# The low half of one query projection and of one key projection is taken ahead of the low parts of the probabilities

### Which function is being tuned?

```python
kv_in = jnp.concatenate((x, lat), axis=-2)          # 750 context rows + 224 latents, width 512
q = jnp.einsum('bld,ed->ble', lat, Wq)
k, v = jnp.split(jnp.einsum('bld,ed->ble', kv_in, Wkv), 2, axis=-1)
logits = jnp.einsum('bhqd,bhkd->bhqk', q * attn_scale, k * attn_scale)
w = jax.nn.softmax(logits, axis=-1)
out = jnp.einsum('bhqk,bhkd->bhqd', w, v)
...
x = x + jnp.einsum('ble,de->bld', out, Wo)
x = x + ffn(layernorm(x))
```

### Which lines change?

The string of VectorE gets a third field in front. Its words are done after the maxima of the step and before the low parts of the step before. It is empty in all steps but two: in step 7 of a batch `Q4` stands there, and in step 8 `K51`, which also goes ahead of `O1`. The order in which the banks are released stays as it was.

```diff
 DVE_ORDER = (
...
-    "Q4 X20+ V12 X30+ Q5 |",
-    "O1 K51 K60 V32 |",
+    "Q4 | X20+ V12 X30+ Q5 |",
+    "K51 | O1 K60 V32 |",
...
                 for ts, b, s in steps():
-                    after_low, after_sums = DVE_ORDER[s].split("|")
+                    after_bias, after_low, after_sums = DVE_ORDER[s].split("|")
                     if 0 <= ts < 16 * B:
                         maxima(ts)
+                    others(after_bias, b)
                     if 0 <= ts - 1 < 16 * B:
                         low_part(ts - 1, 0)
                         low_part(ts - 1, 1)
```

### Where does the old version spend its time?

How to read it: one execution, slowest core, us unless ns; L and a number is a source line. 1 busy time by engine, 2 the same in 40 slices (tenths; PEclk the granted TensorE clock), 3 DMA queues, 4 the chain that set the end, 5 groups by cost and what they waited for, 6 DMA issues and landing times. The chain is left out here.

```text
span 1467.6 us, 28902 instructions
## 1 busy us (share of the span) xinstructions
PE 1360.0 (93%) x11539; PEld 928.1 (63%) x11539; DVE 1156.7 (79%) x1893; ACT 1027.7 (70%) x1591; POOL 43.7 (3%) x222
## 2 busy tenths in 40 slices
PE   3497999999999999999999999999999999977998
PEld 2464677666767675667666766677667766744555
DVE  7756788878888788887888887788778777865888
ACT  2547786777677876786678767876778666756656
POOL 0100000100000000000000000000100000000000
PEclk9798999999999999999999999999999999988999
DMA  7014356655555564546455545556655468685443
GB/s 284 8 55 93 90 114 159 130 121 112 138 122 125 116 166 107 121 114 163 108 127 121 156 98 130 121 129 125 137 114 112 92 146 174 118 182 168 81 111 96
DMA packets 505425, 182.95 MB, mean 125 GB/s; under 512 B 480557, under 2 KB 483421, under 8 KB 504269
## 3 DMA queue, kind: packets, MB, share of 16 engines
q1 hardware_dynamic: 505292, 181.11, 53.8%
HBM read 46.92 MB, written 13.89 MB: 41 GB/s over the span
## 5 line engine op out<-in xcount | busy, mean ns | idle before, releaser
L1026 DVE TENSOR_REDUCE mx<-sc 112x2 f32<-112x1948 f32 x128 | 279.6, 2184 | 61.9 <-PE sc L772 58.7
L846 ACT ACTIVATE probs<-sc,nbias,scales 112x974 f32<-112x974 f32 x240 | 277.0, 1161 | 60.5 <-DVE p_parts L1037 48.3
L1037 DVE SCALAR_TENSOR_TENSOR p_parts<-probs,linv,p_parts 112x974 f16<-112x974 f32 x240 | 284.7, 1228 | 15.2 <-ACT p_parts L855 15.1
L855 ACT ACTIVATE p_parts<-probs,linv 112x974 f16<-112x974 f32 x240 | 255.8, 1103 | 52.8 <-DMA p_t<-p_parts 31.2
L702 PE MATMUL pj<-w_all,xt_hi 128*128 128x256 f16 x1024 | 280.0, 273 | 0.0
L703 PE MATMUL pj<-w_all,xt_hi 128*128 128x256 f16 x1024 | 279.6, 273 | 0.0
L704 PE MATMUL pj<-w_all,xt_lo 128*128 128x256 f16 x1024 | 279.5, 273 | 0.0
L702 PE MATMUL pj<-xt_hi,w_all 128*128 128x487 f16 (+1 forms) x768 | 256.8, 334 | 1.8 <-DVE q_lo L1008 1.1
L703 PE MATMUL pj<-xt_lo,w_all 128*128 128x487 f16 (+1 forms) x768 | 256.0, 333 | 0.0
L704 PE MATMUL pj<-xt_hi,w_all 128*128 128x487 f16 (+1 forms) x768 | 255.1, 332 | 0.0
L789 PE MATMUL ob<-p_t,v_hi 128*64 128x224 f16 x2048 | 163.3, 264 | 8.8 <-issue 7.7
(11 more groups left out here) (193 smaller groups left out, 2036.8 us busy)
## 6 DMA issues: line engine op xcount, KB each, us to landing
rows<-in_ctx SPq DMA_DIRECT2D x8, 1280.0 KB
kv_raw<-in_L_xcond_Wkv SPq DMA_DIRECT2D x4, 1024.0 KB, 8.8
p_t<-p_parts SPq DMA_TRANSPOSE x240, 3.8
rows<-in_x SPq DMA_DIRECT2D x8, 448.0 KB
x_res<-in_x SPq DMA_DIRECT2D x8, 448.0 KB, 3.6
x_scratch<-x_res SPq DMA_DIRECT2D x8, 448.0 KB, 4.0
xn_scratch<-x_res SPq DMA_DIRECT2D x8, 448.0 KB, 3.9
rows<-xn_scratch SPq DMA_DIRECT2D x8, 448.0 KB, 7.4
```

What stands on the lines that cost most here:

```text
L846: nc.scalar.activation(probs_of(ts)[0:QT, a, :].rearrange("q (n k) -> q n k", n=2), sc[0:QT, a, :, 0:KH], ACT.Exp, bias=nbias[0:QT, a:a + ...
L855: nc.scalar.activation(parts_of(ts)[0:QT, a, 0, 0:KEYS], probs_of(ts)[0:QT, a, :], ACT.Copy, scale=linv[0:QT, a:a + 1]).then_inc(p_hi_done, 1)
L1026: nc.vector.tensor_reduce(mx[0:QT], sc[0:QT, :, :, 0:KH], AX.XY, ALU.max).then_inc(mx_ready, 1)
L1037: nc.vector.scalar_tensor_tensor(parts_of(ts)[0:QT, a, 1, 0:KEYS], probs_of(ts)[0:QT, a, :], linv[0:QT, a:a + 1], parts_of(ts)[0:QT, a, 0, ...
```

### What were the times without the change?

| | |
|---|---|
| time, median of 3 runs | 1471.28 us (1469.37 to 1471.36) |
| the profiled execution | 1469.55 us, its span 1467.6 us |
| TensorE matmul busy | 1360.0 us (93%) |
| VectorE busy | 1156.7 us (79%) |
| ScalarE busy | 1027.7 us (70%) |
| mean granted TensorE clock | 0.978 |
| low parts of the probabilities, VectorE, x240 | 284.7 us, 1228 ns each |
| low half of a key projection, VectorE, x128 | 82.7 us, 661 ns each |
| low half of a query projection, VectorE, x64 | 381 ns each (median) |

### Faster or slower?

About level: a run takes 0.23% more time than it did.

The changed kernel takes 1474.8 us (median of 9 runs, 1473.17 to 1476.4); the kernel before, timed beside it, 1471.36 us (9 runs, 1469.37 to 1473.08). The ratio is 1.0023, with a 95% interval of 1.0013 to 1.0034: slower by 3.4 us.

A forecast was written before the change was run, and what follows sets the result against it. The prediction took TensorE to bound the attention. A loss of 0.5 us less a gain of 0.05 us, in 8 batches, made +3.7 us and a forecast of 1475.0 us, range 1470.2 to 1478.5 us.

The forecast's parts named there:

- TensorE's 1.51 us wait in step 7: Step 7, transpose waiting for Q4's low half: it starts 1.51 us sooner, the wait moves behind it, at most 0.05 us won.
- The 0.50 us wait in step 8: Step 8, transpose waiting for K51's low half: it ends 0.5 us sooner, but the scores wait for the exponentials.
- The size of that loss: Step 8: K51 delays the low parts by 0.6 us, scores start about 797.55 instead of 797.02 us, 0.5 us lost.
- The delay is not taken up later: After step 8: TensorE has hardly any other idle time and the chain starts from the late scores, so 0.5 us stays.
- The same loss in all 8 batches: Whole attention: 0.5 us less 0.05 us was charged in each of 8 batches, +3.7 us.
- The prediction's two terms: Per batch: 0.5 us lost in step 8 and at most 0.05 us won in step 7.
- The way to the other side: Steps 7 and 8: with more slack both waits go, seven batches save 2.0 us each, 1457 us; no chance of its own.

### Why was the prediction right, and in which term it was not?

**The outcome and its main cause.** The prediction was 1475.0 us with a range of 1470.2 to 1478.5, slower by over 0.2% being the likeliest. Measured: 1474.8 us, 3.4 us more than the kernel before, ratio 1.0023 (1.0013 to 1.0034). The main cause is this: the low half of the key projection K51 (0.57 us from its start to the next operation's) was put ahead of the low parts of the probabilities, for which the exponentials of the step wait, and for these in turn the next scores. From scores to scores that step took 8.28 us instead of 7.71 in seven of the eight batches, 4.0 us in all. With this move alone the kernel took 1475.75 us against 1470.89; with the other move alone 1470.21 us. With both moves and the two moved low halves cut to 16 columns the same step took 7.78 to 7.80 us, and the kernel 1468.51 us.

**TensorE's 1.51 us wait in step 7 is not won, it moves.** Right. The transpose of the next batch's rows no longer waited for Q4's bank, but the projection after it waited 1.68 us for the bank of the transpose three uses earlier, whose low half VectorE reaches only after the low parts. VectorE does the same work before that point in either order. The time from the scores to this projection was 7.87 us before and after. The prediction had allowed 0.05 us, the time from the end of that low half to the start of the projection. There was nothing in it to win: in all six profiles, before and after, the projection starts 0.05 to 0.07 us after that end, so it already stood at its release in the kernel before, although the profile lists no wait there. That it is VectorE's work up to this release that counts was shown by cutting Q4's low half to 16 columns in its early place: it released a bank that nobody waited for, and the step fell from 10.90 to 10.69 us, by the 0.21 us that VectorE had been spared.

The three banks of this ring cannot simply become four. The Trainium skill ("PSUM — Partial Sum Buffer", section "Specifications (TRN2)" and the section on the matmul accumulator) gives PSUM eight banks of 2 KiB a partition. The kernel's three for projections, four for scores and one for outputs are eight. No run here tried another split.

**The 0.50 us wait in step 8 is not worth anything, since the exponentials end at the same moment.** Right. With K51's low half only ahead of the output's low half, and behind the low parts, the wait before the transpose fell from 0.50 to 0.21 us and the step stayed at 7.71 us; the time was 1471.34 against 1470.89 us, ratio 1.0001 (0.9991 to 1.0012). Two paths ended together at these scores: TensorE's own work with its wait, through at about 797.02 us, and the exponentials, through at 796.87 us, with 0.15 us from there to the start of the scores. So taking away one wait was worth nothing, and lengthening the other path cost all that was added.

**The size of that loss.** The prediction took 0.5 us a batch; it was 0.57 us, the whole of K51's low half. Two terms were mis-sized, in opposite directions. The delay of the exponentials was put at 0.6 us and was 0.57. The start of the scores was put at about 797.55 us for a read-out at 797.47 us, with 0.08 us between, and the traces have 0.14 to 0.15 us, as the rows of the kernel before already did. The 0.53 us that came of it was then rounded down.

**The delay is not taken up later.** Right. The other distances between maxima in batches 0 to 6 are the same within about 0.02 us in both kernels, apart from a few single irregularities, so the seven delays add up.

**The same loss in all 8 batches.** Wrong for the last one, in both terms. In that batch the steps alternate between two buffers of probabilities, so its exponentials do not wait for the low parts of the step before, and step 8 took 7.31 us in either kernel. It has no transposes of a next batch either, so the bank that Q4 releases goes to the key projection K51. There TensorE had waited, and moving Q4 forward took step 7 from 9.37 to 8.80 us. The line in the kernel before:

```profile
1242.91 0.38 PE L702 MATMUL pj<-xt_hi,w_all 128*128 128x487 f16 x1 [0.38 <-DVE q_lo L1008]
```

The idle entry says 0.38 us, but consecutive matmuls overlap in the record: counted from the scores of the step, this projection starts at 6.86 us before and at 6.32 us after. That 0.54 us, and not 0.38, is what the wait cost.

**What was luck.** The prediction's two terms would be 8 x (0.5 - 0.05) = 3.6 us, given as 3.7; read from the steps they are 7 x 0.57 - 0.57 = 3.4 us. That the two come so near is in part luck: a loss too small in seven batches and a loss charged to the eighth, which had none, cancel. Whether the last batch's 0.57 us reaches the end is not settled: step 13 of that batch took between 14.60 and 16.31 us in the six profiles, and with Q4's move alone the ratio was 0.9994 (0.9983 to 1.0005).

**The way to the other side**, that both waits really go and the time is 1457 us, read the idle times of TensorE as gains. They went from the places named, 9.1 and 3.0 us between 200 and 1280 us of the span, and 10.1 and 7.4 us came back elsewhere. Only in the last batch did the step become shorter. The Trainium skill ("Perfetto Trace Analysis", section "Optimization Strategies") advises, where TensorE idles for other engines, to optimise those that block the critical path. By that rule the trace agrees only if the path is followed past the wait that is listed: in step 7 the blocking work was VectorE's total, not the release that the wait named.

### What carries over to other kernels?

A wait listed before an instruction is worth only what remains until the next thing that the same engine waits for: with a ring of buffers, ask what the use after the released one needs (here a release that came only 0.05 to 0.07 us before that use began, in the kernel before as well, which is the time of the handover and no slack), and with a join, when the other path ends (here 0.15 us earlier, the time of the handover). Reordering an in-order engine takes time from one consumer and gives it to another; what goes ahead of work on the recurrent chain (maxima, low parts, exponentials, scores) costs its full length where the engine that limits the round waits for that chain, and shortening it pays in full there (step 8 here: 0.57 us lost, 0.49 us given back by the cut). Elsewhere it costs nothing: in step 7 Q4's 0.30 us ahead of the low parts left the step at 10.90 us. And look at the last round by itself, since its buffers and its companions differ.

### What did the runs show of the hardware that was not expected?

- The steps repeat to within about 0.02 us, over batches, runs and kernels: step 8 took 7.70 to 7.72 us in all of batches 0 to 6 of the three profiles with its old order of low parts. So one profile shows a change of 0.2 us in a step, where the single runs of one kernel range over 3 to 9 us.
- The scatter sits in few places: the first maxima start between 106.64 and 109.51 us in the six profiles, step 13 of the last batch takes 14.60 to 16.31 us, and a single step is now and then longer (11.28 instead of 10.46 us once; 8.94 instead of 7.71 us once, with 9.62 instead of 9.25 in the step after it). The largest part lies behind the attention's last maxima: from there to the end of the span it is 158.7 to 159.1 us in three profiles (the kernel before, the changed one, and the one with the key projection's move alone) and 155.8 to 156.1 us in the other three. In the first 60 us of this stretch the granted clock was 0.88 to 0.91 in the former and 0.93 in the latter. This is as much as the whole effect of the change, so two spans cannot be compared for it.
- Of step 13 of the last batch the traces show where the time goes. The low parts start 4.34 to 4.35 us after its maxima in all six profiles, and the matmuls of the output (L789) behind an idle time of 5.7 to 7.1 us, 8.40 to 9.83 us after the maxima. By the program these wait for probabilities that DMA turns, and shortly before, at 1281.2 us in the kernel before, four loads of the down weights were issued; in the 15 us after that the profile has the DMA engines busy all the time (a share of about 1.0 or more). That the loads hold up the turning is likely, but no run tested it.
- The delay of a handover is constant. In step 8 the scores began 0.14 to 0.15 us after the end of ScalarE's last read-out in batches 0 to 6 of all six profiles, and in step 7 the projection Q5 began 0.05 to 0.07 us after the end of VectorE's low half of X20+. In the kernel before, the profile lists no idle time at either place.
